# Zeros multiplied while the first weights are awaited, and cross-attention's thirty-two batches as one sequence

## The chip, the cores and the metric

One core of one Trainium2 chip runs the whole program. The metric is the device time of one execution in microseconds (us), as the median of a few executions. The core has five engines that work side by side: TensorE (PE: matrix products and transposes, with its weight loads shown apart as PEld), VectorE (DVE), ScalarE (ACT), GpSimd (POOL) and SyncE (SP, which here only issues transfers, DMAs). Each engine works through its own list of instructions in order and waits on semaphores for the others.

## The reference, cut to what matters

A decoder layer on 32 sequences of 32 rows, 512 wide: cross-attention to a context of 257 keys, then self-attention, then a routed mixture of 8 experts, each behind a layer norm and added to the input. The change touches cross-attention alone:

```python
q_hk = (hidden_q @ Wq.T).reshape(b, s, H, K)            # H = 16 heads
q_big = jnp.einsum('bshk,hkq->bshq', q_hk, w_kc_q)
kv_rope = kv_c * cos[None] + _rotate_half(kv_c) * sin[None]
q_r = jnp.einsum('bshq,hqr->bhsr', q_big, W_qr)
k_r = jnp.einsum('bld,hdr->bhlr', kv_rope, W_kr)
attn = jax.nn.softmax(jnp.einsum('bhsr,bhlr->bhsl', q_r, k_r), axis=-1)   # 257 keys
ctx_c = jnp.einsum('bhsl,bld->bhsd', attn, kv_rope)
```

## The kernel before, in words

The program is a row of blocks that follow one another: `prepare`, `cross_attention`, `project_context`, `self_attention`, `moe`. A block starts when every engine has ended the one before.

`prepare` merges the weights Wq, w_kc_q and W_qr into one matrix (`m1`), by four groups of four heads. SP loads the groups in order, each as three transfers (`kcq`, `wqr`, `wq`), with the rows x between them. PE's order is the list `steps`: for a group g the transposes `kcqT` (line 325, 12 of them, copied out by ACT at line 229), the products `m2` (line 332, 24 of 64 columns, copied by DVE) and the products `m1` (line 340, 32 of 64 columns, split by ACT and DVE into a high and a low part); between them the normed rows are turned (`xT`, line 346). Nothing runs on PE before the identity matrix and the first `kcq` have landed. Results go through a ring of 8 PSUM banks.

`cross_attention` works on 4 groups of 8 batches, so batch n is (i, b) with n = 8i + b. For one batch, step by step: `sc`, the scores of 4 head groups (PE, 12 matmuls; DVE takes the maxima, ACT the exponentials); `rc`, the reciprocal of the sums on DVE (line 629), after which POOL writes the weights of the last key, `end` (line 564, 128 x 4), and scales the 256 other weights (line 566); `aT`, the transposes of the weights (line 706, 8 on PE, then ACT and DVE split them); `av`, the products with the keys (6 of 512 columns on PE), which DVE adds to the last key's share and writes out (line 639). `aT` and `av` of a batch stand two steps behind its `sc` (LAG = 2), and `attn` has three buffers. The queries of the next group are made in between: `qr` (12 matmuls of 256 columns) one per step, and the last two `qr` and all `qp` (line 663) at the end of a group.

The 257th key does not fit the 128-row tiles. Its weight has to reach all 128 partitions: SP stores `end` to DRAM (line 510, 128 pieces of 16 bytes, row p holding the 4 head groups of (head, row) pair p) and reads the 2 KB back to every partition (`end_all`, line 515). DVE's line 639 then reads `end_all` with a stride of 4 floats, since the PSUM bank has the head group outermost.

SP's list in this block is, for n = 0 to 31: store the output of batch n-2 (line 505, waits until line 639 has ended for it); at the first batch of a group but the last, load the keys of the next group (line 376, 8 transfers); then `share_end(n)`: wait for `end`, store it, wait until it has landed, read it back. One thing at a time, in that order.

At the end of a group the kernel before drains: `aT` and `av` of the group's last two batches run among the last `qr` and the `qp` of the next group, before the next group's first `sc`, and its first two steps have no `aT` and `av`.

Of the kernel before, what the change touches and what calls it, by code (L numbers as in the profile page):

```python
# [21 lines left out]
F32 = mybir.dt.float32  # L22
F32R = mybir.dt.float32r
I32 = mybir.dt.int32
U32 = mybir.dt.uint32
ALU = mybir.AluOpType
# [3 lines left out]
P = 128  # L30
# [95 lines left out]
def prepare(nc, A, sh):  # L126
# [11 lines left out]
    with ExitStack() as ctx:  # L138
# [19 lines left out]
        last_a, last_b = sb("last_a", [B, DC]), sb("last_b", [B, DC])  # L158
        NB = 8
        ring = [ctx.enter_context(nc.psum_tensor(f"p_ring{n}", [P, BANK], F32)) for n in range(NB)]  # L160
# [4 lines left out]
        ready, hi_done, free, kcqT_done = sem("ready"), sem("hi"), sem("free"), sem("kcqT_done")  # L165
        xn_done, dve_chain, last_done = (sem(n) for n in ("xn_done", "dve_chain", "last_done"))

# [18 lines left out]
        with nc.Block() as block:  # L186
# [61 lines left out]
            def _(dve):  # L248
# [9 lines left out]
                def norm(t):  # L258
                    if t >= 2:
                        dve.wait_ge(ready, job["xT", t - 2] + 1)  # L260
                    ln.apply(t, xn[:, t % 2], x[:, t]).then_inc(xn_done, 1)

                for s in steps:
                    if s == ("m2", NG - 1):
# [42 lines left out]
            @block.tensor  # L307
            def _(pe):
                pe.wait_ge(ident_in, 16)
                for s in steps:  # L310
                    if s not in job:
                        continue
                    n = job[s]
                    bank = ring[n % NB]
# [83 lines left out]
def cross_attention(nc, A, sh):  # L398

    with ExitStack() as ctx:  # L400
# [42 lines left out]

        def late_ranks(i):

            return queries(i, 0) + [("qr", i, PAIRS - 2), ("qr", i, PAIRS - 1)] + queries(i, 1)

        def keys(i, k):
# [8 lines left out]
        for i in range(SG):  # L457
            more = i + 1 < SG
            for b in range(GB):
                if b >= LAG:  # L460
                    steps += probs(i, b - LAG)
                steps += [("sc", i, b)]
                if more and b < SLOTS:
                    steps += [("qr", i + 1, b)]
                if b >= LAG:
                    steps += [("av", i, b - LAG)]
                if b == 1:
                    steps += keys(i, 1)
                if more and b == 5:
                    steps += keys(i + 1, 0)  # L470
                k, ahead = divmod(b, BT)
                this = ("rope", i, 1) if k == 0 else ("rope", i + 1, 0)
                next_ = ("rope", i + 1, 0) if k == 0 else ("rope", i + 1, 1)
                if this[1] < SG:
                    steps += [[(*this, 2), (*this, 3)], [], [(*this, 4)], []][ahead]
                if next_[1] < SG:
                    steps += [[], [(*next_, 0)], [], [(*next_, 1)]][ahead]
                steps += [("rc", i, b)]
            a, z = GB - LAG, GB - 1
            if more:  # L480
                steps += probs(i, a) + queries(i + 1, 0) + [("qr", i + 1, PAIRS - 2), ("av", i, a)] + queries(i + 1, 1)
                steps += [("qr", i + 1, PAIRS - 1)] + probs(i, z) + queries(i + 1, 2) + [("av", i, z)] + queries(i + 1, 3)
            else:
                steps += probs(i, a) + [("av", i, a)] + probs(i, z) + [("av", i, z)]

# [9 lines left out]
        with nc.Block() as block:  # L495
            @block.sync
            def _(sp):
# [9 lines left out]
                def share_end(n):  # L507
                    u = n % BUFS
                    sp.wait_ge(end_done, n + 1)
                    sp.dma_start(sh.end_dram[n], end[:, u]).then_inc(end_out[u], 16)  # L510
                    if n >= BUFS:
                        sp.wait_ge(free, job["av", *divmod(n - BUFS, GB)] + 1)
                    sp.wait_ge(end_out[u], 16 * (n // BUFS + 1))
                    row = sh.end_dram[n].rearrange("p g -> (p g)").unsqueeze(0).to_broadcast([P, 4 * P])
                    sp.dma_start(end_all[:, u], row).then_inc(end_in[u], 16)
# [85 lines left out]
            def _(dve):  # L601
                for s in steps:
# [27 lines left out]
                    elif s[0] == "aT":  # L630
                        split_lo(nc, aT_lo[:, s[3]], bank[:, :], aT_hi[:, s[3]]).then_inc(free, 1)
                    elif s[0] == "av":
                        _, i, b = s
                        n = nth(i, b)
                        if n >= OUTS:
                            dve.wait_ge(out_done[n % OUTS], 16 * (n // OUTS))
                        dve.wait_ge(end_in[n % BUFS], 16 * (n // BUFS + 1))

                        nc.vector.scalar_tensor_tensor(
                            out[n % OUTS].rearrange("p (g h s) -> p g h s", g=4, h=4),  # L640
                            end_all[:, n % BUFS].rearrange("p (h s g) -> p g h s", h=4, g=4), sh.lastT[:, n:n + 1],
                            bank[:, :].rearrange("p (g h s) -> p g h s", g=4, h=4), ALU.mult, ALU.add).then_inc(free, 1)

# [985 lines left out]
def decoder_layer(nc, A):  # L1629
    with ExitStack() as ctx:  # L1630
# [3 lines left out]
        sh = Shared()  # L1634
        sh.end_dram = nc.dram_tensor("last_key_weights", (B, P, 4), F32, kind="Internal").ap()
        sh.ctx_dram = nc.dram_tensor("ctx_out", (NT, P, BT, H * S), F32, kind="Internal").ap()
# [62 lines left out]
```

## Time and profile before

| | us |
|---|---|
| median of 3 executions (1125.94 to 1131.32) | 1131.27 |
| profiled execution | 1136.73 |
| its span, first to last instruction | 1135.0 |
| `prepare` in that span | 0 to 60.8 |
| cross-attention, from its start into the first scores of the last group | 60.8 to 236.2 |
| the rest of its last group | 236.2 to 285.2 |
| everything behind it | 285.2 to 1135.0 |

In the span PE is busy 1025.6 us (90%), DVE 602.9, ACT 387.8, POOL 335.0. The page prints the span in 40 slices; the row PEclk gives the granted TensorE clock in tenths of the full 2.4 GHz. A timeline row reads: start, duration, engine, line, operation, output <- inputs, count, and in brackets the engine's idle time ahead of it with what ended that. Rows that repeat are merged, so a row with x12 covers twelve instructions.

### The profile page before, as it was taken

How to read it: one execution, taken by the hardware profiler on the slowest of the kernel's cores; microseconds unless marked ns; L12 is line 12 of the kernel's file. 1: busy time of each engine (PE TensorE's matmuls, PEld its weight loads, DVE VectorE, ACT ScalarE, POOL GpSimd, SP SyncE). 2: the span in 40 equal slices, each digit the busy share in tenths (PEclk: the TensorE clock that was granted, in tenths of full speed). 3: DMA queues.
4: the chain of work that ended last, by engine and by line, in shares of the span. 5: the costliest groups of instructions: out<-in, count | busy, mean ns of one | idle time of the engine just before them, and what ended most of it. 6: DMA issues, size and time to landing. Idle time of an engine off the chain costs nothing. (4 is left out here: it accounts for less than half of the span.)

```text
span 1135.0 us, 15725 instructions
## 1 busy us (share of the span) xinstructions
PE 1025.6 (90%) x5747; PEld 859.0 (76%) x5748; DVE 602.9 (53%) x1022; ACT 387.8 (34%) x734; POOL 335.0 (30%) x256
## 2 busy tenths in 40 slices
PE   7999999986699969999999987667999999999995
PEld 7988888875468857878787876656888888888884
DVE  2647787885543334473736466441266545557361
ACT  2346666664232121120202111331255425344240
POOL 0238685842010000000000000342254552556261
PEclk9999999999799988999999999568999999999999
DMA  9413433323742131101011001932156653666200
GB/s 331 127 38 84 108 92 107 99 69 105 280 162 87 37 121 47 39 27 37 22 47 38 1 1 31 390 120 107 40 180 209 204 193 117 207 224 233 84 23 15
DMA packets 76148, 127.23 MB, mean 112 GB/s; under 512 B 12375, under 2 KB 25399, under 8 KB 75072
## 3 DMA queue, kind: packets, MB, share of 16 engines
q1 hardware_dynamic: 70176, 111.84, 29.7%
q0 software_dynamic: 4880, 12.59, 3.4%
q10 hardware_dynamic: 1040, 2.10, 0.5%
q8 instruction: 33, 0.54, 0.2%
q14 instruction: 19, 0.16, 0.1%
HBM read 112.03 MB, written 17.89 MB: 114 GB/s over the span
## 5 line engine op out<-in xcount | busy, mean ns | idle before, releaser
L64 PE MATMUL f_up<-f_w_hi,f_xT_lo 128*128 128x512 f32 x320 | 129.5, 405 | 1.4 <-DVE f_xT_lo L59 1.4
L66 PE MATMUL f_up<-f_w_hi,f_xT_hi 128*128 128x512 f32 x320 | 125.8, 393 | 0.0
L65 PE MATMUL f_up<-f_w_lo,f_xT_hi 128*128 128x512 f32 x320 | 125.6, 392 | 0.0
L1231 POOL TENSOR_TENSOR f_w_lo<-f_raw,f_w_hi 128x2048 fp32r<-128x2048 f32 x19 | 101.5, 5368 | 56.4 <-ACT f_w_hi L1329 56.4
L1329 ACT CAST f_w_hi<-f_raw 128x2048 fp32r<-128x2048 f32 x48 | 91.8, 1916 | 35.4 <-PE f_up L66 18.4
L1231 DVE TENSOR_TENSOR f_w_lo<-f_raw,f_w_hi 128x1024 fp32r<-128x1024 f32 (+1 forms) x57 | 99.8, 1781 | 3.1 <-issue 1.9
L954 POOL COPY s_v<-s_v_all 128x1024 f32<-128x1024 f32 x4 | 4.2, 1042 | 322.1 <-PE s_ring L66 322.1
L597 ACT ACTIVATE x_attn<-x_score,x_negmax 128x257 f32<-128x257 f32 x128 | 59.0, 475 | 49.5 <-DVE x_negmax L625 49.4
L59 DVE TENSOR_TENSOR f_hT_lo<-f_hT,f_hT_hi 128x512 fp32r<-128x512 f32 x40 | 27.6, 691 | 90.1 <-ACT f_hT_hi L1343 90.1
L1343 ACT CAST f_hT_hi<-f_hT 128x512 fp32r<-128x512 f32 x40 | 23.5, 587 | 140.5 <-PE f_hT L1577 140.5
L64 PEld LDWEIGHTS f_up<-f_w_hi,f_xT_lo 128*128 128x128 f32 x320 | 60.8, 190 | 13.2 <-DVE f_xT_lo L59 1.8
L66 PEld LDWEIGHTS f_up<-f_w_hi,f_xT_hi 128*128 128x128 f32 x320 | 60.6, 189 | 13.3
L65 PEld LDWEIGHTS f_up<-f_w_lo,f_xT_hi 128*128 128x128 f32 x320 | 60.8, 190 | 11.4
L64 PE MATMUL f_y_bank<-f_w_hi,f_hT_lo 128*128 128x512 f32 x160 | 62.4, 390 | 1.5 <-DVE f_hT_lo L59 1.5
L66 PE MATMUL f_y_bank<-f_w_hi,f_hT_hi 128*128 128x512 f32 x160 | 62.5, 391 | 0.0
L65 PE MATMUL f_y_bank<-f_w_lo,f_hT_hi 128*128 128x512 f32 x160 | 62.3, 389 | 0.0
L566 POOL TENSOR_TENSOR x_attn<-x_attn,x_recip 128x1024 f32<-128x1024 f32 x32 | 60.6, 1895 | 0.0
L64 PE MATMUL s_ring<-s_woT_hi,s_o_lo 128*128 128x512 f32 x128 | 51.9, 405 | 2.3 <-DVE s_o_lo L59 2.3
L64 PE MATMUL o_acc<-o_wm_hi,o_c_lo 128*128 128x512 f32 x128 | 50.5, 394 | 1.7 <-DVE o_wm_lo L59 1.7
L64 PE MATMUL s_ring<-s_xT_hi,s_wqT_lo 128*128 128x512 f32 x128 | 51.9, 406 | 0.0
L65 PE MATMUL o_acc<-o_wm_lo,o_c_hi 128*128 128x512 f32 x128 | 50.5, 395 | 0.0
L66 PE MATMUL o_acc<-o_wm_hi,o_c_hi 128*128 128x512 f32 x128 | 50.5, 394 | 0.0
(281 smaller groups left out, 2533.2 us busy)
## 6 DMA issues: line engine op xcount, KB each, us to landing
f_raw<-in_w SPq DMA_DIRECT2D x32, 1024.0 KB, 5.0
f_raw<-in_ffn_wo SPq DMA_DIRECT2D x16, 1024.0 KB, 7.6
x_end_all<-last_key_weights SPq DMA_DIRECT2D x32, 256.0 KB, 3.4
o_raw<-ctx_out SPq DMA_DIRECT2D x8, 1024.0 KB, 4.8
ctx_out<-ctx_tile SPq DMA_DIRECT2D x22, 256.0 KB, 3.9
p_wq<-in_Wq SPq DMA_DIRECT2D x4, 1024.0 KB, 10.1
x_raw<-in_ctx SPq DMA_DIRECT2D x32, 128.0 KB, 3.2
o_wo<-in_Wo SPq DMA_DIRECT2D x4, 1024.0 KB, 10.0
```

The costliest lines, as they stand in the source:

```text
L59: return nc.vector.tensor_tensor(out, value, hi.bitcast(F32), ALU.subtract)
L64: nc.tensor.matmul(out, lhs_lo, rhs_hi, start=first, stop=False)
L65: nc.tensor.matmul(out, lhs_hi, rhs_lo, start=False, stop=False)
L66: return nc.tensor.matmul(out, lhs_hi, rhs_hi, start=False, stop=last)
L566: nc.gpsimd.tensor_tensor(attn[:, at, :, 0:LC * P], attn[:, at, :, 0:LC * P], recip[:, at].unsqueeze(2).to_broadcast([P, 4, LC * P]), ALU. ...
L597: nc.scalar.activation(attn[:, n % THREE, g], score[g][:, 0:L], ACT.Exp, bias=negmax[:, n % THREE, g:g + 1], accum_out=total[:, n % THREE, ...
L954: nc.gpsimd.tensor_copy(v[:, :, :], v_all[:, :, j * P:(j + 1) * P]).then_inc(v_done, 1)
L1231: return engine.tensor_tensor(w_lo[:, p, at], raw[:, p, at], w_hi[:, p, at].bitcast(F32), ALU.subtract)
L1329: nc.scalar.copy(w_hi[:, p], raw[:, p]).then_inc(hi_done[p], 1)
L1343: nc.scalar.copy(hT_hi[:, u], hT_bank[u][:, :].rearrange("p (q t) -> p q t", q=QH)).then_inc(hT_hi_done, 1)
```

## The change

Three things are edited.

1. `prepare` gets two tiles of zeros, set by DVE at the start, and a PSUM bank for them (the ring has 7 banks instead of 8). PE multiplies zeros 11 times (128x512) before it waits for the identity, and 8 times more before the first `m2`.
2. The steps of cross-attention run through all 32 batches with the same lag: `aT` and `av` of batch n-2 now also stand in the first two steps of a group, behind and between its `sc`, and the end of a group has only the `qr` and `qp` of the next.
3. The last key's weights lie in DRAM as [4][128] instead of [128][4]. The store then writes 512 pieces of 4 bytes; the read back is the same 2 KB to each partition, and line 639 reads it without a stride.

```diff
+        idle_w, idle_x = (ctx.enter_context(nc.sbuf_tensor(f"p_idle_{n}", [P, w], F32R)) for n, w in (("w", P), ("x", BANK)))
-        NB = 8
+        NB = 7
+        idle_bank = ctx.enter_context(nc.psum_tensor("p_idle_bank", [P, BANK], F32))
...
+                nc.vector.memset(idle_w[:, :].bitcast(F32), 0.0).then_inc(idle_set, 1)
+                nc.vector.memset(idle_x[:, :].bitcast(F32), 0.0).then_inc(idle_set, 1)
...
+                def keep_busy(count):
+                    for _ in range(count):
+                        nc.tensor.matmul(idle_bank[:, :], idle_w[:, :], idle_x[:, :], start=True, stop=True)
+                pe.wait_ge(idle_set, 2)
+                keep_busy(11)
                 pe.wait_ge(ident_in, 16)
                 for s in steps:
                     if s not in job:
                         continue
+                    if s == ("m2", 0):
+                        keep_busy(8)
...
-                if b >= LAG:
-                    steps += probs(i, b - LAG)
+                n = GB * i + b
+                if n >= LAG:
+                    steps += probs(*divmod(n - LAG, GB))
                 steps += [("sc", i, b)]
                 if more and b < SLOTS:
                     steps += [("qr", i + 1, b)]
-                if b >= LAG:
-                    steps += [("av", i, b - LAG)]
+                if n >= LAG:
+                    steps += [("av", *divmod(n - LAG, GB))]
...
             if more:
-                steps += probs(i, a) + queries(i + 1, 0) + [("qr", i + 1, PAIRS - 2), ("av", i, a)] + queries(i + 1, 1)
-                steps += [("qr", i + 1, PAIRS - 1)] + probs(i, z) + queries(i + 1, 2) + [("av", i, z)] + queries(i + 1, 3)
-            else:
-                steps += probs(i, a) + [("av", i, a)] + probs(i, z) + [("av", i, z)]
+                steps += queries(i + 1, 0) + [("qr", i + 1, PAIRS - 2)] + queries(i + 1, 1) + [("qr", i + 1, PAIRS - 1)]
+                steps += queries(i + 1, 2) + queries(i + 1, 3)
+        for b in range(GB - LAG, GB):
+            steps += probs(SG - 1, b) + [("av", SG - 1, b)]
...
-                    sp.dma_start(sh.end_dram[n], end[:, u]).then_inc(end_out[u], 16)
+                    sp.dma_start(sh.end_dram[n].rearrange("g p -> p g"), end[:, u], allow_slow_non_contiguous=True).then_inc(end_out[u], 16)
...
-                    row = sh.end_dram[n].rearrange("p g -> (p g)").unsqueeze(0).to_broadcast([P, 4 * P])
+                    row = sh.end_dram[n].rearrange("g p -> (g p)").unsqueeze(0).to_broadcast([P, 4 * P])
...
-                        nc.vector.scalar_tensor_tensor(
-                            out[n % OUTS].rearrange("p (g h s) -> p g h s", g=4, h=4),
-                            end_all[:, n % BUFS].rearrange("p (h s g) -> p g h s", h=4, g=4), sh.lastT[:, n:n + 1],
-                            bank[:, :].rearrange("p (g h s) -> p g h s", g=4, h=4), ALU.mult, ALU.add).then_inc(free, 1)
+                        nc.vector.scalar_tensor_tensor(out[n % OUTS], end_all[:, n % BUFS], sh.lastT[:, n:n + 1], bank[:, :],
+                                                       ALU.mult, ALU.add).then_inc(free, 1)
...
-        sh.end_dram = nc.dram_tensor("last_key_weights", (B, P, 4), F32, kind="Internal").ap()
+        sh.end_dram = nc.dram_tensor("last_key_weights", (B, 4, P), F32, kind="Internal").ap()
```

## Rows read from the trace of the kernel before

**Rows 1.** Busy time by stretch: stretch, its length, each engine's busy time (instructions), PEclk, DMA.

```profile
0.00:60.80 60.80, 51.46 (x313) 50.58 (x314) 26.53 (x65) 19.67 (x36) 7.39 (x10) 1.00 0.65 214
...
81.00:236.20 155.20, 146.33 (x1103) 129.87 (x1102) 121.74 (x253) 102.05 (x307) 110.26 (x94) 1.00 0.35 98
236.20:285.20 49.00, 34.89 (x212) 28.90 (x211) 32.70 (x68) 25.64 (x84) 18.68 (x17) 0.97 0.32 86
```

**Rows 2.** Timeline of PE in `prepare`, 10 to 48 us.

```profile
10.02 5.35 PE L332 MATMUL p_ring<-p_wqr,p_kcqT 128*128 128x64 f32 x24 [0.77 <-ACT p_kcqT L229]
15.16 2.77 PE L325 MATMUL p_ring<-ident,p_kcq 128*128 128x128 f32 x12
17.72 6.93 PE L340 MATMUL p_ring<-p_m,p_wq 128*128 128x64 f32 x32
...
37.99 2.77 PE L325 MATMUL p_ring<-ident,p_kcq 128*128 128x128 f32 x12
```

**Rows 3.** Timeline of PE at the end of `prepare`, 45 to 60.9 us.

```profile
47.17 3.68 PE L340 MATMUL p_ring<-p_m,p_wq 128*128 128x64 f32 x32
50.69 2.84 PE L332 MATMUL p_ring<-p_wqr,p_kcqT 128*128 128x64 f32 x24
...
60.84 0.36 PE L64 MATMUL x_ring<-xT_hi,m_lo 128*128 128x256 f32 x1 [1.67 <-PEq L186]
```

**Rows 4.** Busy time by stretch, three stretches at either clock.

```profile
61.30:64.50 3.20, 3.20 (x17) 3.20 (x16) 0.42 (x1) 0.37 (x1) 0.03 (x1) 0.50 0.34 94
...
266.10:272.00 5.90, 4.04 (x27) 3.37 (x27) 3.69 (x9) 2.89 (x12) 2.05 (x2) 1.00 0.35 93
...
320.70:324.00 3.30, 3.30 (x9) 2.65 (x8) 2.29 (x1) 0.37 (x1) 0.00 (x0) 0.50 0.69 288
```

**Rows 5.** Timeline of PE: gaps ahead of matmuls.

```profile
270.34 0.47 PE L64 MATMUL x_ring<-x_aT_hi,x_kv_lo 128*128 128x512 f32 x1 [1.85 <-DVE x_aT_lo L59]
...
320.34 0.56 PE L64 MATMUL o_acc<-o_wm_hi,o_c_lo 128*128 128x512 f32 x1 [1.69 <-DVE o_wm_lo L59]
```

**Rows 6.** DMA issues: names, engine, count, KB each, us to landing.

```profile
p_kcq<-in_w_kc_q SPq DMA_DIRECT2D x1, 768.0 KB, 11.4
...
p_kcq<-in_w_kc_q SPq DMA_DIRECT2D x1, 768.0 KB, 5.3
...
ident<-in_ident SPq DMA_DIRECT2D x1, 64.0 KB, 1.8
...
f_gate<-in_gate_w SPq DMA_DIRECT2D x1, 16.0 KB, 1.8
```

**Rows 7.** Timeline of SP's issues: start, time to issue, line, names.

```profile
3.38 0.80 SPq L196 DMA_DIRECT2D p_kcq<-in_w_kc_q  x1
...
30.66 0.47 SPq L196 DMA_DIRECT2D p_kcq<-in_w_kc_q  x1
...
126.83 4.46 SPq L376 DMA_DIRECT2D x_raw<-in_ctx  x8
...
136.74 0.34 SPq L510 DMA_DIRECT2D last_key_weights<-x_end  x1
...
259.13 0.32 SPq L515 DMA_DIRECT2D x_end_all<-last_key_weights  x1
...
259.97 0.43 SPq L510 DMA_DIRECT2D last_key_weights<-x_end  x1
264.89 0.32 SPq L515 DMA_DIRECT2D x_end_all<-last_key_weights  x1
```

**Rows 8.** Groups of DVE instructions: line, form, count | busy us, mean ns | idle before.

```profile
L639 DVE SCALAR_TENSOR_TENSOR ctx_tile<-x_end_all,lastT,x_ring 128x512 f32<-128x512 f32 x22 | 25.2, 1145 | 10.7 <-DMA x_end_all<-last_key_weights 7.1 <-PE x_ring L66 3.4
L1490 DVE SCALAR_TENSOR_TENSOR ctx_tile<-f_y_bank,f_weight,ctx_tile 128x512 f32<-128x512 f32 x20 | 14.9, 746 | 65.4 <-DMA ctx_tile<-out,f_id_now 35.2 <-PE f_y_bank L66 30.2
```

**Rows 9.** Timeline of DVE: the add of the last key.

```profile
262.51 1.12 DVE L639 SCALAR_TENSOR_TENSOR ctx_tile<-x_end_all,lastT,x_ring 128x512 f32<-128x512 f32 x1 [1.93 <-DMA x_end_all<-last_key_weights]
```

**Rows 10.** Timeline of PE: transposes of the weights of one batch.

```profile
126.72 1.04 PE L706 MATMUL x_ring<-ident,x_attn 128*128 128x128 f32 x8
```

More of the change, by code:

```diff
@@ L165, in prepare @@
         ready, hi_done, free, kcqT_done = sem("ready"), sem("hi"), sem("free"), sem("kcqT_done")
-        xn_done, dve_chain, last_done = (sem(n) for n in ("xn_done", "dve_chain", "last_done"))
+        xn_done, dve_chain, last_done, idle_set = (sem(n) for n in ("xn_done", "dve_chain", "last_done", "idle_set"))
         def keyless(g):
@@ L442, in queries @@
             return [("qp", i, jj, e) for jj in quads for e in range(2)]
-        def late_ranks(i):
-            return queries(i, 0) + [("qr", i, PAIRS - 2), ("qr", i, PAIRS - 1)] + queries(i, 1)
         def keys(i, k):
@@ L478, in cross_attention @@
                 steps += [("rc", i, b)]
-            a, z = GB - LAG, GB - 1
             if more:
-                steps += probs(i, a) + queries(i + 1, 0) + [("qr", i + 1, PAIRS - 2), ("av", i, a)] + queries(i + 1, 1)
-                steps += [("qr", i + 1, PAIRS - 1)] + probs(i, z) + queries(i + 1, 2) + [("av", i, z)] + queries(i + 1, 3)
-            else:
-                steps += probs(i, a) + [("av", i, a)] + probs(i, z) + [("av", i, z)]
+                steps += queries(i + 1, 0) + [("qr", i + 1, PAIRS - 2)] + queries(i + 1, 1) + [("qr", i + 1, PAIRS - 1)]
+                steps += queries(i + 1, 2) + queries(i + 1, 3)
+        for b in range(GB - LAG, GB):
+            steps += probs(SG - 1, b) + [("av", SG - 1, b)]
         job = numbered(steps, ("qr", "qp", "kT", "aT", "av"))
```

## The prediction

> **What bounds the kernel now.** I read the busy time by stretch first, then PE's timeline in `prepare`, SP's and DVE's in cross-attention, and last the groups of DVE instructions and the landings of the transfers. The reader is to see four things.
>
> First, `prepare` takes 60.8 us and PE is busy for 51.5 of them [rows 1], yet for half that time at the lower of its two clock levels. Twelve `kcqT` transposes take 2.77 us at 15.16 and again at 37.99; 32 `m1` products take 6.93 us at 17.72 and 3.68 at 47.17; 24 `m2` products take 5.35 and 2.84 [rows 2, 3]. The ratio of 1.9 is that of 1.2 to 2.4 GHz. The column of the granted clock reads 1.00 over this stretch; I go by the durations. PE had worked almost without a pause from 10.0 us on before the rate rose, at about 40.5, the end of the transposes of 37.99.
>
> Second, in the first three groups of cross-attention PE is close to its limit: 146.33 us busy of 155.20, so 8.9 us idle [rows 1]. Per batch (24 of them) that is 6.10 us of PE in 6.47 us.
>
> Third, the last group is not bound by PE: 34.89 us busy of 49.0 [rows 1]. There SP's round trip sets the pace. The read back of one batch is issued at 259.13, that of the next at 264.89 [rows 7]: 5.76 us a batch, of which 4.92 lie between the issue of the 2 KB store (259.97) and the read, as the store queues behind the transfers ahead of it. The read of 259.13 is what DVE waits for until 262.51 [rows 9], 3.4 us later, and the reciprocal that makes the next `end` stands behind it on DVE.
>
> Fourth, when a group starts SP spends 4.46 us on issuing the next group's keys, at 126.83; the next `end` is stored only at 136.74 [rows 7], so this costs nothing now.
>
> **The change part by part.** The sum is made on the profiled execution, span 1135.0 and time 1136.73 us. The median of the runs, 1131.27, is 5.5 lower; I take the differences over to it unchanged.
>
> *The zeros.* Eleven matmuls of 512 columns take 0.43 us each at 1.2 GHz (512 / 1.2), 4.7 us together. The first transposes start at 10.02 - 0.77 - 2.8 = 6.45 us, when their weights are in [rows 2], so 11 zeros started before 1.7 us are over by then; the two fills on DVE cost well under that. I expect the clock to be high by about 6 to 8 us, since long rows of dense matmuls raised it elsewhere: it was at 0.50 in 61.3 to 64.5 and in 320.7 to 324.0 with PE busy throughout, and back soon after [rows 4]. Then 12 transposes take 1.4 us, 8 zeros 8 x 0.21 = 1.7, the 24 `m2` 2.84 [rows 3]: 6.45 + 1.4 + 1.7 + 2.84 = 12.4 us. The next transposes need the second `kcq`, issued at 3.38 and landed 11.4 us later [rows 6, 7]: 14.8 us. PE waits 2.4 us, a wait that the kernel before does not have, because there the low clock fills it.
>
> What does a pause do to the clock? After 1.67 us of idle ahead of 60.84 and after 1.69 ahead of 320.34 it was at 0.50 [rows 3 to 5]. After 1.85 ahead of 270.34 it stayed at 1.00 [rows 4, 5]. So a pause of 2.4 us is more likely than not to bring it down, and I take that: from 14.8 on the old course at the old rate. Gained are 15.16 - 14.8 = 0.4 us and about as much again from transposes that still run fast: -0.8 us. If it stays up it is another case (below). The range is from there to a loss of 8 x 0.43 = 3.4 less the 0.77 idle that the zeros fill, +2.6 us, if zeros do not raise the clock at all.
>
> The Trainium skill (TensorE: Matmul & The Clock Gate, section Why this matters for your kernels) warns of longer pauses between bursts than this one, and by that rule the clock would stay up and the sum would be that of the first rival. The two pauses of 1.67 and 1.69 us speak against it.
>
> *One sequence.* Before the last group's first scores PE no longer has two batches of `aT` and `av`: 2 x (1.04 + 6 x 0.23), with 1.04 from [rows 10] and 0.23 as 512 columns at 2.4 GHz and a little, is 4.8 us. That work moves into the group, where 14.1 us of PE are idle. As SP's chain of eight batches starts that much sooner, the end does too: -4.8 us (between 0, if the chain starts no sooner, and this). In the other groups the same work only changes its place; of 8.9 us idle I take 2 back, a share of what the drains and the add on DVE cost (between 0 and 8.9).
>
> Against it: SP's list. The keys' loads stand behind the store of batch n-2, and that now waits for an `av` which runs after the group's first `sc`, not before. So at n = 8 and n = 16 the 4.46 us of issuing [rows 7] fall between that store and a ready `end`, with 1 MB ahead of it in the queues. SP's pace when it has work waiting is 5.76 us a batch, PE's 6.10: SP recovers 0.34 a batch, 2.7 in a group, and misses 1.8 us in each of two groups: +3.5 us. PE meets it as a wait on DVE, where line 639 waits for the read and everything behind it on DVE (reciprocals, the low parts of the queries) with it.
>
> *The last key by head group.* Line 639 takes 1.145 us with its stride; the same operation of the same size without one takes 0.746 [rows 8]. 32 x 0.4 = 12.8 us of DVE, nearly all beside PE; it is in the 2 us above. The store goes from 128 pieces to 512 for the same 2 KB. No row shows pieces of 4 bytes going to DRAM. From below: 512 pieces of 32 bytes landed in 1.8 us (`f_gate`), as did 128 of 512 bytes (the identity) [rows 6], so 0. From above I let the whole 4.92 us between store and read be the price of its 128 pieces, an extreme, and the extra 384 would add 15 us. I take 0.1 us, near the row it resembles. At 0.1 SP's pace is 5.86, it recovers 1.9 a group and misses 2.6 twice, 5.1 in place of 3.5, and the last group's eight round trips add 0.8.
>
> The Trainium skill (DMA: Bandwidth & Descriptors, section Rules for kernel authors) says that a last dimension that is not contiguous becomes one descriptor per element and should be rearranged; that counts against this edit, and is the second rival.
>
> Sum: -0.8 - 2 - 4.8 + 5.1 + 0.8 = -1.7 us, 1131.27 - 1.7 = 1129.6, say 1130.
>
> **The rivals.**
>
> *The clock stays high through the wait* (0.30). For it: the 1.85 us that did no harm. Then `prepare` is bound by its loads. The last `kcq` is issued at 30.66 and lands 5.3 us later, at 36.0 [rows 6, 7]. Behind it stand 1.4 of transposes, 3.68, 2.84, 2 of turns and 3.68 + 0.1 [rows 3]: 49.7, and with the same 1.67 to the next block 51.3 against 60.84: -9.5 in place of -0.8. Total 1131.27 - 9.5 - 0.9 = 1121.
>
> *The store in pieces of 4 bytes is slow* (0.20), the case on the other side. At 0.5 us more per store SP's pace is 6.26, above PE's 6.10: two groups miss 4.46 + 1.3 = 5.8 each, the first 1.3, the last adds 4: -0.8 - 2 - 4.8 + 11.5 + 1.3 + 4 = +9.2, 1140. It decides from about 0.2 us per store (sum zero: 3.5 + 24 x 0.17 = 7.6), and reaches 0.5% at about 0.4. For it: SP's pace is already within 0.34 us of PE's, so each tenth counts 24 times or more. Against it: `f_gate`.
>
> *Zeros do not count* (0.08): the change of `prepare` only adds 2.6, and the sum is +1.7, 1133. Nothing in the profile has zeros to show.
>
> **How the numbers follow.** Forecast 1130 with 0.42; its own range 1124 to 1136, from the 2 us that could be 8.9 and the +5.9 of SP that could be twice that. Range 1117 to 1141: below lies a fifth of the first rival, above half of the second; 0.18 is left out. Faster or slower by over 0.5% (5.7 us, about what a measurement of this kernel can tell from no change): faster 0.10 + 0.25 = 0.35; slower 0.16 of the second rival, 0.05 of the forecast, 0.02 of the others, 0.23; within 0.5% the rest, 0.42.
>
> **What would show it.** The second `kcqT` starts near 14.8 in every case; if its 12 transposes and the 32 `m1` behind it take 1.4 and 3.7 us, the first rival holds, if 2.8 and 6.9 the forecast. The first block then ends near 60 or near 51. In SP's timeline the eight loads of n = 8 stand after the first `end` of that group is ready, and the store to read distance shows the price of 512 pieces against 4.92 and less. DVE should wait for `x_end_all` at line 639 in the second and third group, and line 639 should take 0.75 us. The last group's first store should come about 5 us sooner after the queries. The prediction is wrong if `prepare` shortens by more than 3 us, if reads in the second group follow at under 5.5 us with no DVE wait, or if the store alone takes over 0.3 us longer.

## The result and the profile after

The changed kernel takes 1303.49 us (median of 4 executions, 1299.23 to 1307.26) against 1131.30 us: ratio 1.152, interval 1.146 to 1.159, so 172 us slower. The prediction said 1130, range 1117 to 1141. The second rival's mechanism came, at thirteen times its price.

The profiled execution took 1299.23 us (span 1297.5). Cross-attention, from its first matmul to SP's first issue for the next block, went from 60.84:285.98 to 60.76:449.97, so 225.1 to 389.2 us: 164 us more, and the two profiled executions differ by 162.5. First SP's timeline after, as [rows 7] (start, time to issue, line, names):

```profile
85.01 0.37 SPq L519 DMA_DIRECT2D last_key_weights<-x_end  x1
93.00 0.33 SPq L524 DMA_DIRECT2D x_end_all<-last_key_weights  x1
93.38 0.43 SPq L519 DMA_DIRECT2D last_key_weights<-x_end  x1
104.35 0.33 SPq L524 DMA_DIRECT2D x_end_all<-last_key_weights  x1
...
445.06 0.32 SPq L524 DMA_DIRECT2D x_end_all<-last_key_weights  x1
```

The store of 85.01 has nothing ahead of it. SP waits until it has landed before it issues the read, and that takes 7.99 us; the same store before took 1.43 (85.10 to 86.53). From the first read to the last there are 31 steps in 352.1 us, 11.4 us a batch, where PE's work for one is 6.10 [rows 1]. DVE's groups, as [rows 8], show who pays:

```profile
L648 DVE SCALAR_TENSOR_TENSOR ctx_tile<-x_end_all,lastT,x_ring 128x512 f32<-128x512 f32 x22 | 16.4, 746 | 131.2 <-DMA x_end_all<-last_key_weights 131.2
L648 DVE SCALAR_TENSOR_TENSOR x_more_out<-x_end_all,lastT,x_ring 128x512 f32<-128x512 f32 x10 | 7.5, 746 | 57.7 <-DMA x_end_all<-last_key_weights 57.7
```

The add itself became as fast as forecast (746 ns, before 1145), and waits 188.9 us for the read in place of 11.3. PE is busy for 244.8 us in cross-attention (200.9 before) for the same work: with the new waits between its matmuls the granted clock there averages 0.79 (0.98 before).

Where in the 8 us does the store's time lie? The transfers in the window 84:95, in 40 slices of 0.275 us (busy share of the DMA engines in tenths, GB/s):

```profile
DMA  7100000710000000000000000000000000000000
GB/s 222 35 0 0 0 0 0 6 1 0 0 0 0 0 0 0 0 0 0 0 0 0 0 0 0 0 0 0 0 0 0 0 0 0 0 0 0 0 0 0
```

The first two slices are transfers issued earlier; the pieces move in slices 7 and 8, 85.9 to 86.5 us. Then nothing moves, and the landing is reported 6.5 us later. In the kernel before, the pieces of the same store had moved by 86.1 us, and the read went out at 86.53, 0.4 us later. So the pieces are not slow to send; their completion is late.

`prepare` after, PE's timeline as [rows 2, 3]:

```profile
1.66 5.06 PE L316 MATMUL p_idle_bank<-p_idle_x,p_idle_w 128*128 128x512 f32 x11 [1.66 <-DVE p_idle_x L266]
6.62 1.61 PE L338 MATMUL p_ring<-ident,p_kcq 128*128 128x128 f32 x12
...
9.92 2.79 PE L345 MATMUL p_ring<-p_wqr,p_kcqT 128*128 128x64 f32 x24
15.02 2.83 PE L338 MATMUL p_ring<-ident,p_kcq 128*128 128x128 f32 x12 [2.31 <-DMA p_kcq<-in_w_kc_q]
17.65 6.92 PE L353 MATMUL p_ring<-p_m,p_wq 128*128 128x64 f32 x32
...
60.76 0.36 PE L64 MATMUL x_ring<-xT_hi,m_lo 128*128 128x256 f32 x1 [1.66 <-PEq L188]
```

The clock is high by 6.62 us, PE waits 2.31 us for the second `kcq`, and works at the lower rate behind it: the forecast's course, with 0.08 us gained at its end instead of 0.8.

### The profile page after: what moved, and what is told of

Same layout as the page of the kernel before. It is cut to its first block and busy times, and to the rows that moved or that the text cites. A ratio compares the mean times of both kernels' runs of the same rounds, so it can differ in the third digit from the quotient of the medians.

```text
span 1297.5 us, 15765 instructions
## 1 busy us (share of the span) xinstructions
PE 1070.0 (82%) x5766; PEld 897.8 (69%) x5767; DVE 595.1 (46%) x1024; ACT 391.2 (30%) x734; POOL 333.4 (26%) x256
## 2 busy tenths in 40 slices
DMA packets 88436, 127.23 MB, mean 98 GB/s; under 512 B 24663, under 2 KB 37687, under 8 KB 87360
## 5 line engine op out<-in xcount | busy, mean ns | idle before, releaser
L64 PE MATMUL f_up<-f_w_hi,f_xT_lo 128*128 128x512 f32 x320 | 130.0, 406 | 1.4 <-DVE f_xT_lo L59 1.4
L64 PE MATMUL x_ring<-x_aT_hi,x_kv_lo 128*128 128x512 f32 x64 | 34.9, 545 | 86.4 <-DVE x_aT_lo L59 86.4
L64 PEld LDWEIGHTS x_ring<-x_aT_hi,x_kv_lo 128*128 128x128 f32 x64 | 16.0, 249 | 92.2 <-DVE x_aT_lo L59 90.0
L648 DVE SCALAR_TENSOR_TENSOR ctx_tile<-x_end_all,lastT,x_ring 128x512 f32<-128x512 f32 x22 | 16.4, 746 | 131.2 <-DMA x_end_all<-last_key_weights 131.2
L64 PEld LDWEIGHTS f_up<-f_w_hi,f_xT_lo 128*128 128x128 f32 x320 | 61.1, 191 | 13.2 <-DVE f_xT_lo L59 1.8
L66 PEld LDWEIGHTS f_up<-f_w_hi,f_xT_hi 128*128 128x128 f32 x320 | 60.8, 190 | 13.3
L713 PE MATMUL x_ring<-ident,x_attn 128*128 128x128 f32 x256 | 44.3, 322 | 31.2 <-DVE ctx_tile L648 19.0
L713 PEld LDWEIGHTS x_ring<-ident,x_attn 128*128 128x128 f32 x256 | 37.1, 170 | 39.1 <-DVE ctx_tile L648 20.1
L64 PE MATMUL f_y_bank<-f_w_hi,f_hT_lo 128*128 128x512 f32 x160 | 62.3, 390 | 1.5 <-DVE f_hT_lo L59 1.5
```

The costliest lines, as they stand in the source:

```text
L64: nc.tensor.matmul(out, lhs_lo, rhs_hi, start=first, stop=False)
L66: return nc.tensor.matmul(out, lhs_hi, rhs_hi, start=False, stop=last)
L648: nc.vector.scalar_tensor_tensor(out[n % OUTS], end_all[:, n % BUFS], sh.lastT[:, n:n + 1], bank[:, :], ALU.mult, ALU.add).then_inc(free, 1)
L713: mm = nc.tensor.transpose(bank[:, g * P:(g + 1) * P], attn[:, m % THREE, g, c * P:(c + 1) * P], sh.ident[:, :])
```

## The experiments

Medians differ between chips, so whole runs are compared by their ratio to the kernel before on the same chip. In cross-attention I take the time from its first matmul to SP's last read: 219.8 us before, 384.3 after.

### Which part costs

`e1`: the change without its third part (old store and add). `e2`: the third part alone. `e3`: one sequence alone. `e4`: the zeros alone. Each diff is that part of the change's own.

```diff
- sp.dma_start(sh.end_dram[n].rearrange("g p -> p g"), end[:, u], ...)      # e1: after -> old layout
+ sp.dma_start(sh.end_dram[n], end[:, u])
- (old layout)                                                              # e2: before -> by head group
+ sp.dma_start(sh.end_dram[n].rearrange("g p -> p g"), end[:, u], ...)
```

> The changed kernel with the old layout of the last-key weights (128 pieces of 16 bytes, strided add); zeros and one sequence stay. Theory S (the store in 512 pieces of 4 bytes is the whole loss): the time falls back to where the forecast's other terms put it, -0.8 of the zeros, -2 and -4.8 of one sequence, +3.5 of SP: 1127, within 1120 to 1133; SP's store to read falls from 10 us to about 5, DVE's wait for x_end_all from 189 us to under 25. Rival Q (the queue order of one sequence makes a good part of the loss, the store only makes it visible): over 1150.

> The kernel before with the layout by head group alone. Theory S: nearly all of the loss comes with it, 32 round trips of about 11.4 us against 6.1 to 6.5 us a batch, about 32 x 5 = 160 us: 1290, within 1270 to 1320. Rival Q: the store costs only where one sequence puts the keys' loads behind it, so under 1200 here.

> The kernel before with cross-attention's batches as one sequence alone. Forecast's terms: -4.8 (last group) -2 (the others, of which some belongs to the faster add) +3.5 (SP's key loads ahead of a ready end at n = 8 and 16): 1128, within 1124 to 1134, and DVE waits for x_end_all in the second and third group. Rival: SP's order costs nothing because the end is made later as well: 1124 or below. Rival on the other side: moved batches bring no gain in the last group and SP's order costs all of its 4.46 us twice: 1140.

> The kernel before with the zeros alone (and one bank less in prepare's ring). Forecast: prepare ends within 1 us of before, since the wait for the second kcq lets the clock fall again: 1130.5, within 1128 to 1133, the second kcqT at 14.8 us and slow. Rival: prepare's end does not matter for the next block, or the clock behaves otherwise in another execution, then 1121.

| | ratio (interval) |
|---|---|
| e1, zeros and one sequence | 1.0008 (0.9994 to 1.0023) |
| e2, layout alone | 1.182 (1.179 to 1.185) |
| e3, one sequence alone | 0.9993 (0.9977 to 1.0009) |
| e4, zeros alone | 1.0021 (1.0003 to 1.0040) |

The store is the whole loss; rival Q falls. The layout alone costs 206 us, more than within the change and more than the 160 expected: in e2 SP's reads stand 18.2 to 20.1 us apart where a group starts (281.97 to 302.02), as the drain and the queries come between, and with one sequence 13.7 at most. That makes 20 of the 44 us by which e2's 31 steps are longer; its other steps are longer too (12.1 against 11.2 us on average), and why is open. So with one sequence the store's loss is smaller by 34 us, and by itself one sequence brings nothing that can be measured. In cross-attention it brings 2.5 (e1) and 3.0 us (e3); the forecast's terms without the store's, -2 - 4.8 + 3.5, were -3.3. The zeros alone cost 0.2%, though `prepare` ended at 57.78 in e4's profile, 3.1 us sooner than before; where the time goes, the traces do not settle.

### What makes small pieces late

Six runs of the changed kernel change the pieces, and read back as many bytes of other rows, so that their outputs leave out the last key's weights. The first store, which is alone in the queue, is the price. The times of e5 to e15 in the table are of one execution each.

```diff
- sh.end_dram[n].rearrange("g p -> p g"), end[:, u]
+ sh.end_dram[n, :, :, 0].rearrange("g p -> p g"), end[:, u]       # e5: (B, 4, P, 16), 64 bytes apart
+ sh.end_dram[n, 0:1].rearrange("g p -> p g"), end[:, u, 0:1]      # e6: 128 pieces; e13: 16, e15: 64 of them
+ sh.end_dram[n].rearrange("a p g -> p a g"), end[:, u] as (a g)   # e7: (B, 2, P, 2), 8 bytes each
+ sh.end_dram[n, :, 0:1], end[:, u, 0:1]                           # e14: (B, P, 4), 16 bytes apart
```

> The changed kernel, its 512 pieces of 4 bytes now stored 64 bytes apart instead of side by side. The read back of the same size takes other rows of the context, so this output leaves the last key's weights out; only the price of the store is measured. The first store of cross-attention, which has nothing ahead of it, took 8.0 us from its issue to that of the read (1.43 us for 128 pieces of 16 bytes). Theory P (each piece has its price, wherever it goes): 8.0 us again, cycle of a batch 11 us, time near 1300. Theory L (pieces that lie side by side in DRAM hold each other up, 16 of them in every 64 bytes against 4 before): under 2.5 us, time below 1150.

> The changed kernel, of whose store only one head group is left: 128 pieces of 4 bytes side by side, 512 bytes. The read back takes other rows, and the last key's weights are left out of the output. Theory P (number of pieces): the lone store takes 1.4 us up to a quarter of 8.0, 2.0 us, time near 1130. Theory L (pieces side by side hold each other up, in as many stretches of 64 bytes at once as there are): 16 pieces still fall in each 64 bytes, 8.0 us, time near 1300.

> The changed kernel with its store in 256 pieces of 8 bytes, side by side (two head groups to a piece). The read back takes other rows, and the last key's weights are left out of the output. Theory P: 1.43 us and 128 more pieces at (8.0 - 1.43) / 384 = 17 ns, 3.6 us. Theory L: 8 pieces in each 64 bytes, between 1.43 us for 4 and 8.0 us for 16, by a straight line also 3.6 us. The run gives the price's course; if the store takes over 6 us or under 2, it is neither line.

> The changed kernel, of whose store only 16 pieces of 4 bytes are left, side by side in 64 bytes of DRAM (the read back takes other rows; the last key's weights are left out of the output). Theory L64 (pieces in the same 64 bytes hold each other up, one after the other): the lone store takes 7 to 8 us, as with 128 pieces in 512 bytes (7.8) and 512 in 2 KB (8.0). Rival (the hold-up is of a larger stretch, or of the many pieces in it): 16 pieces are few, under 2 us.

> The changed kernel, whose store holds 128 pieces of 4 bytes that lie 16 bytes apart (the read back takes other rows; the last key's weights are left out of the output). Theory L64: four pieces in each 64 bytes, as before the change with pieces of 16 bytes: 1.4 us for the lone store. Rival (a piece of under 16 bytes is dear by its size): 128 pieces of 4 bytes took 7.8 us side by side, so about that again.

> The changed kernel, of whose store 64 pieces of 4 bytes are left, side by side in 256 bytes of DRAM (the read back takes other rows; the last key's weights are left out of the output). Lone stores so far: 16 side by side 1.34 us, 32 in each 512 bytes 1.43, 64 in each 512 bytes (8-byte pieces, four such stretches) 2.80, 128 in 512 bytes 7.8 and in four such stretches 8.0. Theory L512 (what counts is how many pieces fall in one stretch of some hundred bytes, not how many there are in all): 2.5 to 3.5 us. Rival (two pieces of different partition groups in the same 64 bytes are what is dear, however many pieces there are): 64 pieces are half of 128, about 4 us or more.

| pieces | where | lone store, us | time, us |
|---|---|---|---|
| 512 of 4 B (after) | side by side | 7.99 | 1303 |
| 128 of 4 B (e6) | side by side, 512 B | 7.81 | 1266 |
| 64 of 4 B (e15) | side by side, 256 B | 7.41 | 1220 |
| 16 of 4 B (e13) | side by side, 64 B | 1.34 | 1123 |
| 256 of 8 B (e7) | side by side | 2.80 | 1164 |
| 128 of 16 B (before) | side by side | 1.43 | 1131 |
| 128 of 4 B (e14) | 16 B apart | 1.43 | 1131 |
| 512 of 4 B (e5) | 64 B apart | 1.93 | 1119 |

SP's timeline of e5, e15 and e13, in this order; the read is issued when the store has landed:

```profile
83.00 0.37 SPq L519 DMA_DIRECT2D last_key_weights<-x_end  x1
84.93 0.35 SPq L524 DMA_DIRECT2D x_end_all<-in_ctx  x1
```

```profile
79.84 0.54 SPq L519 DMA_DIRECT2D last_key_weights<-x_end  x1
87.25 0.34 SPq L524 DMA_DIRECT2D x_end_all<-in_ctx  x1
```

```profile
85.29 0.33 SPq L519 DMA_DIRECT2D last_key_weights<-x_end  x1
86.63 0.35 SPq L524 DMA_DIRECT2D x_end_all<-in_ctx  x1
```

Neither the number of pieces (512 cost 1.93 us, 64 cost 7.41) nor their size (e14) nor the number in one stretch of 64 bytes (e13) is the price by itself, nor the count in 512 bytes (64 in e7 and in e15, 2.80 and 7.41). What all the dear ones share is that many 4-byte pieces lie side by side over more than 64 bytes. Theories P and L64 fell, and so did L512; the rival named beside L512 (pieces of different partition groups in the same 64 bytes) is not ruled out by e15's 7.41. A landing is made of sixteen increments of a semaphore, whose times the traces keep: those of e15's store come one after another from 81.39 to 87.24, those of e13's all between 86.43 and 86.61. The cause below that is open.

The Trainium skill (DMA: Bandwidth & Descriptors, section Rules for kernel authors) says that a last dimension with a stride becomes one descriptor per element. The trace agrees: 88436 packets against 76148, 12288 more, which is 32 x 384. But e5 has as many, and its store costs 0.5 us more than before, not 6.6.

### What sets the pace of a batch

With pieces 64 bytes apart, cross-attention took 204.3 us (58.74 to 263.07), 13 less than e1: as much as the add's 32 x 0.4 us, which the prediction held for hidden. `e12` has that add alone, `e11` another order of steps.

```diff
- nc.vector.scalar_tensor_tensor(out ... "p (g h s) -> p g h s", end_all ... "p (h s g) -> p g h s", ...)   # e12, on e1
+ nc.vector.scalar_tensor_tensor(out[n % OUTS], end_all[:, n % BUFS], ...)
-                steps += [("sc", i, b)]                                        # e11, on e10 (below)
                 if more and b < SLOTS:
                     steps += [("qr", i + 1, b)]
+                steps += [("sc", i, b)]
```

> The run with the old layout of the store (zeros and one sequence kept), whose add reads the weights without a stride, as if they lay by head group: the last key's weights come in the wrong order, only the time of the add is changed, 0.40 us per batch. The prediction held these 12.8 us of DVE for hidden beside TensorE. Theory D (a loop of DVE and ACT sets the pace where SP does not): batches of the first group at 4.95 us instead of 5.33, and about 3 us less there; in the other groups SP's round trips of 5.6 us hold, so from the first matmul of cross-attention to the last read 217.4 - 3 to 6 = 211 to 214 us; time 1128. Rival (the add counts everywhere in full): 217.4 - 12.7 = 204.7 us, as with pieces 64 bytes apart, time 1120. Rival (hidden, as predicted): 216 to 217.4 us, time 1132.

> As the run before, and in each batch the next group's product of ranks (qr) stands ahead of the scores instead of behind them, on every engine. Theory D (not TensorE but a loop of DVE and ACT sets the batch's 5.33 us: DVE's add and the low parts of the transposed weights, its first maximum, then ACT's four exponentials and its copy of qr, for which DVE waits 1.27 us; so 0.4 us of the add counted in full, 12.7 us over 32 batches in the run with pieces 64 bytes apart): the copy of qr no longer stands behind the exponentials, the batch falls to what TensorE needs, 4.95 to 5.1 us in the first group, 18 batches by 0.3, 5 us in all: 1123. Rival (TensorE sets the pace, as the prediction read it from its busy time): no change, within 1 us.

DVE's timeline of the kernel before in the first group, and of e11:

```profile
96.30 1.43 DVE L625 TENSOR_REDUCE x_negmax<-x_score 128x1 f32<-128x257 f32 x4
99.00 0.42 DVE L59 TENSOR_TENSOR x_qr_lo<-x_ring,x_qr_hi 128x256 fp32r<-128x256 f32 x1 [1.27 <-ACT x_qr_hi L576]
99.34 1.13 DVE L639 SCALAR_TENSOR_TENSOR ctx_tile<-x_end_all,lastT,x_ring 128x512 f32<-128x512 f32 x1
100.38 0.17 DVE L629 RECIPROCAL x_recip<-x_total 128x4 f32<-128x4 f32 x1
100.46 1.26 DVE L59 TENSOR_TENSOR x_aT_lo<-x_ring,x_aT_hi 128x512 fp32r<-128x512 f32 x2
101.64 1.42 DVE L625 TENSOR_REDUCE x_negmax<-x_score 128x1 f32<-128x257 f32 x4
```

```profile
98.00 1.18 DVE L635 SCALAR_TENSOR_TENSOR ctx_tile<-x_end_all,lastT,x_ring 128x512 f32<-128x512 f32 x1 [0.69 <-PE x_ring L66]
...
103.14 1.17 DVE L635 SCALAR_TENSOR_TENSOR ctx_tile<-x_end_all,lastT,x_ring 128x512 f32<-128x512 f32 x1 [0.68 <-PE x_ring L66]
```

Before, DVE waits for nothing of PE: its one wait is for ACT's copy of `qr`, which stands behind four exponentials that DVE's own maxima release. That loop of 5.34 us (96.30 to 101.64) is the pace. With the ranks first DVE waits for PE instead, and a batch takes 5.14 us. In e12 the adds follow at 4.94 us (93.75, 98.69, 103.63), shorter by the add's whole 0.40. So theory D holds in the first group, and in the third as well, where the adds follow at 4.94 to 4.96 us in e12 and at 5.34 to 5.35 in e1. In the second group, which the key loads start late, e12's DVE meets another wait:

```profile
143.46 0.75 DVE L648 SCALAR_TENSOR_TENSOR ctx_tile<-x_end_all,lastT,x_ring 128x512 f32<-128x512 f32 x1 [0.58 <-DMA x_end_all<-last_key_weights]
149.10 0.75 DVE L648 SCALAR_TENSOR_TENSOR ctx_tile<-x_end_all,lastT,x_ring 128x512 f32<-128x512 f32 x1 [0.60 <-DMA x_end_all<-last_key_weights]
```

There (5.64 us from add to add, and up to 7.2) and in the last group SP's round trip is the pace, and what DVE gains is waited for: the adds of e12 wait 22.4 us for the read, those of e1 14.6. Taken by the last add of each group, e12 is 1.5 and 1.4 us shorter than e1 in the first and third group, and 1.9 and 0.3 longer in the second and the last. So e12's cross-attention took 216.6 us, 0.8 less than e1, where theory D asked for 211 to 214. The sum is the forecast's, that the add is hidden, but by SP in two groups, not by PE in all. e11's took 216.8, 1.8 more than e10's 215.0, where 5 less were expected: three batches of a group take 5.14 us and the fourth 5.5, so that its first group is 0.1 us shorter than e10's. The ratio of e12, 0.9930 (0.9897 to 0.9962), lies further below e1's than 0.8 us; the two ran on different chips, and that rest is open.

e5's 13 us take both a cheaper add and a cheaper store. `e14`, with e5's add and read back but 128 pieces 16 bytes apart, took 214.7, so about 10 of them are the store's. Alone, that store is 0.5 us dearer than the old one. Behind the first group, with other transfers about, e5's takes 3.4 us to the read on average, e14's 4.0; why is open.

### The key loads, and the waits in `prepare`

`e8` (on e1) and `e10` (on e3) move the key loads ahead of the store of batch n-2; `e9` (on e8) adds zeros ahead of two more waits.

```diff
+                    if b == 0 and i + 1 < SG: load_keys(i + 1, 0); load_keys(i + 1, 1)    # e8, e10
                     if n >= LAG: store(n - LAG)
-                    if b == 0 and i + 1 < SG: load_keys(i + 1, 0); load_keys(i + 1, 1)
+                    if s == ("kcqT", 1, 0): keep_busy(12)                                 # e9
+                    if s == ("kcqT", 3, 0): keep_busy(14)
```

> Zeros and one sequence with the old layout, and SP issues the next group's keys ahead of the store of batch n-2 at n = 8 and n = 16, while the queries run. Theory K (the forecast's term: the key loads behind that store cost 3.5 us, as SP starts the group late and the first end stands behind 1 MB): 1132.7 - 3.5 = 1129, read to read in the second group near 5.3 instead of 5.6 us, DVE's wait for x_end_all down from 14.6 to under 10 us. Rival: SP catches up in the group's slack anyway, within 1 us of 1132.7.

> The kernel before with one sequence and the keys' loads first, no zeros, old layout. Theory K: 3.5 us below one sequence alone (1131.3), 1128; rival: as that, 1131. Beside the run with zeros it shows again what the zeros as they are bring: by the run of zeros alone +2 us, by the forecast -0.8.

> The kernel of the run before (loads first), with 12 more zeros ahead of the second kcqT and 14 ahead of the fourth, so that TensorE does not stand still for these weights. Theory C (the pause of some 2 us lets the clock fall): the second kcqT and the m1 behind it take 1.5 and 3.7 us, the first matmul of cross-attention comes at 51 to 53 us instead of 60.7, the time 8 us below the run before, 1121. Rival F (the clock also falls without a pause, at a moment that changes from execution to execution): prepare ends between 53 and 61 us and the times spread over several us, 1125 or above.

Ratios, all on one chip: e8 0.9951 (0.9930 to 0.9971), e10 0.9930 (0.9902 to 0.9958), e11 0.9919 (0.9887 to 0.9951), e9 0.9911 (0.9876 to 0.9946). SP's timeline of e3 and then of e10 at n = 8:

```profile
126.52 0.34 SPq L501 DMA_DIRECT2D ctx_out<-ctx_tile  x1
126.90 4.37 SPq L376 DMA_DIRECT2D x_raw<-in_ctx  x8
131.32 0.46 SPq L506 DMA_DIRECT2D last_key_weights<-x_end  x1
```

```profile
125.18 4.02 SPq L376 DMA_DIRECT2D x_raw<-in_ctx  x8
131.22 0.36 SPq L501 DMA_DIRECT2D ctx_out<-ctx_tile  x1
131.63 0.43 SPq L506 DMA_DIRECT2D last_key_weights<-x_end  x1
```

In e3 the loads hold SP for 4.4 us between the store it waited for and the `end`, as the forecast had it; in e10 they are out during the queries. Counted from the block's first matmul (54.02 and 58.70), this `end` goes out 77.3 us into the block in e3 and 72.9 in e10. Theory K holds in the sum: cross-attention falls from 216.8 to 215.0 us (e10) and from 217.4 to 214.6 (e8), 1.8 and 2.8 of the 3.5 us. Its signs came in part: e8's step into the second group falls from 14.8 to 9.9 us, but DVE still waits 11.6 us for the read, where under 10 was expected, and the steps within that group do not fall (5.7 us on average, 5.4 in e1). The ratios fell by more (0.6%) than that, on another chip than e1 and e3; I go by the trace.

e9's `prepare`, PE's timeline:

```profile
12.26 3.02 PE L316 MATMUL p_idle_bank<-p_idle_x,p_idle_w 128*128 128x512 f32 x12
15.12 1.53 PE L342 MATMUL p_ring<-ident,p_kcq 128*128 128x128 f32 x12
16.48 3.68 PE L357 MATMUL p_ring<-p_m,p_wq 128*128 128x64 f32 x32
```

With the wait filled the clock stays high and cross-attention starts at 52.30 us (theory C, and the first rival's 51.3), in `e16` below at 52.31. But the moment of the rise is not fixed: with no zeros at all `prepare` ended at 60.84 (before), 60.56 (e2), 59.52 (e11), 58.70 (e10) and 54.02 us (e3), with zeros as in the change between 53.2 and 64.9. The averages are 58.7 us without zeros (5 profiles) and 58.8 with them (11): as they stand in the change, the zeros bring nothing. The length of a pause does not settle it: after 1.81 us (e2) and 2.31 us (after) the clock had fallen, after 1.97 us (e3) and 2.21 us (e6) it had not. And in the run `e17` below it fell after 1.89 us that no zeros fill, so that `prepare` ended at 57.67. A single profile says little of the zeros; e9 against e8 gives -0.4%, with intervals that overlap.

The Trainium skill (TensorE: Matmul & The Clock Gate, section Why this matters for your kernels) warns of idle gaps between bursts that are longer than these, so by it the clock would have stayed up. The trace differs: it was low behind pauses of 1.81, 1.89 and 2.31 us.

### Is the layout worth anything with large pieces?

Both versions stand on e9 and turn `end` so that the store sends 4 pieces of 512 bytes: `e16` by four 32x32 transposes on DVE, `e17` by one transpose on PE. `e17` also issues the keys at another place, which no run separates from the turning.

```diff
+ nc.vector.transpose(end_turned[:, at], end[at, :])               # e16, 4 per batch, and the end itself on DVE
+ nc.tensor.transpose(bank[0:4, 0:P], end[:, m % BUFS], ident)     # e17, behind the ranks of the next batch
+ nc.vector.tensor_copy(end_turned[:, :], bank[0:4, 0:P])
+ sp.dma_start(sh.end_dram[n], end_turned[...])
```

> The version with one sequence, loads first and the waits of prepare filled with zeros (ratio 0.991 to before), and the layout by head group reached in another way: DVE makes the end itself and turns it by four transposes of 32 by 32, so that the store goes out in 4 pieces of 512 bytes and the add reads without a stride. Nothing is left out. Theory W (the layout was worth its gain, only the pieces were wrong): the lone store takes at most 1.4 us, SP's read to read falls from 5.7 to about 5 us in the groups after the first, 18 to 24 batches by 0.3 to 0.7: 5 to 12 us less, ratio 0.980 to 0.987. Rival (five more small operations per batch on DVE, 0.1 us each by the reciprocal's spacing, and its wait for the store ahead eat up the 0.4 us of the add and lengthen the loop of DVE and ACT): ratio 0.991 or above.

> The version with one sequence, loads first and the waits of prepare filled with zeros (ratio 0.991 to before), with the layout by head group reached by TensorE: it turns the end of batch n-1 (one transpose, 128 by 4) behind the ranks of batch n, DVE copies the 4 by 128 result, the store goes out in 4 pieces of 512 bytes and the add reads without a stride; the keys are issued ahead of the last store of a group. Nothing is left out. Theory W (the loop of DVE and ACT and SP's round trip set the pace): DVE's loop is 5.33 - 0.40 + 0.10 to 0.20 = 5.0 to 5.1 us, SP's round trip with a 1.2 us store is no limit, so batches of 5.1 to 5.3 us in every group against 5.33 in the first and 5.7 in the others: 24 x 0.5 = 10 us less in cross-attention, 213 to 203 to 207 us, ratio 0.982 to 0.987. Rival (the ring of four banks, which now has five jobs a batch, or the transpose, which waits for the end from GpSimd, makes TensorE wait): batches of 5.7 us or more, ratio 0.991 or above.

e16: 1.0086 (1.0059 to 1.0112). e17: 0.9851 (0.9817 to 0.9884), 1119.11 us, 1.5% less than the kernel before. SP's timeline of e16, DVE's of e16 (first group), DVE's of e17 and then of e9 (second group):

```profile
130.37 0.36 SPq L521 DMA_DIRECT2D ctx_out<-ctx_tile  x1
131.65 0.28 SPq L526 DMA_DIRECT2D last_key_weights<-x_end_turned  x1
132.91 0.34 SPq L531 DMA_DIRECT2D x_end_all<-last_key_weights  x1
```

```profile
91.77 0.42 DVE L59 TENSOR_TENSOR x_qr_lo<-x_ring,x_qr_hi 128x256 fp32r<-128x256 f32 x1 [1.27 <-ACT x_qr_hi L588]
...
93.24 0.89 DVE L653 STREAM_TRANSPOSE x_end_turned<-x_end 32x32 f32<-32x32 f32 x4
...
98.05 0.42 DVE L59 TENSOR_TENSOR x_qr_lo<-x_ring,x_qr_hi 128x256 fp32r<-128x256 f32 x1 [1.27 <-ACT x_qr_hi L588]
```

```profile
141.41 0.42 DVE L59 TENSOR_TENSOR x_qr_lo<-x_ring,x_qr_hi 128x256 fp32r<-128x256 f32 x1 [1.27 <-ACT x_qr_hi L596]
141.75 0.27 DVE L632 COPY x_end_turned<-x_ring 4x128 f32<-4x128 f32 x1
141.95 0.73 DVE L663 SCALAR_TENSOR_TENSOR ctx_tile<-x_end_all,lastT,x_ring 128x512 f32<-128x512 f32 x1
...
146.54 0.42 DVE L59 TENSOR_TENSOR x_qr_lo<-x_ring,x_qr_hi 128x256 fp32r<-128x256 f32 x1 [1.28 <-ACT x_qr_hi L596]
```

```profile
139.48 1.14 DVE L652 SCALAR_TENSOR_TENSOR ctx_tile<-x_end_all,lastT,x_ring 128x512 f32<-128x512 f32 x1
144.81 1.13 DVE L652 SCALAR_TENSOR_TENSOR x_more_out<-x_end_all,lastT,x_ring 128x512 f32<-128x512 f32 x1
```

In both the store lands in 1.2 to 1.3 us in most batches (27 of 32 in e16, 28 in e17), in e16 with 256 KB issued 1.3 us ahead of it. That is not shown to be the pieces' doing. Those 256 KB had landed 2.3 us after their issue, at about 132.7, before the read went out, and the old store, too, took 1.45 us where it stood 1.55 behind such a transfer (112.74 in the kernel before). Turned, the `end` goes out later behind the output's store, 1.3 us and more where it had been 0.4 to 0.5 for the most part. Issued 0.48 behind it, e17's last store took 2.94 us, those of e9's last group 3.5 to 5.2.

In e16 DVE never waits for a read, and its loop is the pace: 6.28 us from 91.77 to 98.05, 0.94 more than 5.34, which is the small operations (1.3) less the add's 0.4. In e17 a batch of the second group takes 5.13 us and more (141.41 to 146.54, 5.1 to 5.5 in all), where e9's takes 5.33 (139.48 to 144.81): SP's 5.7 had not ruled there, and nothing is gained. Cross-attention takes 209.4 us to the last read, 3.7 less than e9. By the last add of each group, the first three groups take 3.5 us more than in e9 and the last 7.1 less (36.5 against 43.6); it is in the last that e9's DVE waits for the read, 11.0 of 12.1 us. The expectation was 203 to 207. So theory W holds for the last group alone; that the ratio came out within its 0.982 to 0.987 does not bear out the rest of it.

## Why the prediction was wrong

- **Step that failed: "the store goes from 128 pieces to 512 ... I take 0.1 us".** It measured 6.6 us alone (8.0 against 1.43), and from store to read 10.0 us on average against 3.1 before. It lay within the bounds 0 to 15, but the value was taken from `f_gate`, a read of 32-byte pieces into SBUF [rows 6]; for 4-byte pieces written side by side to DRAM there was no row. The error was to let a row of the other direction pull the value to the lower end, and to let the range reach only to half of a rival at 0.5 us, when the term's upper end, 15 us, counts 24 times or more.
- **SP's pace.** Held: once the store is dear enough, every part of it is paid per batch. Wrong: that SP had 0.34 us to spare, 6.10 less 5.76. The 6.10 spreads the queries between the groups over the batches; within a group the batches follow at 5.34, less than SP's 5.76, and SP has nothing to recover. With 6.6 in place of 0.1 the same sum gives 32 x (5.76 + 6.6 - 6.5) = 188 us; 164 were lost, mainly because the pace became 11.4 us and not 12.4.
- **The zeros.** The course held (fast at 6.62, wait to 15.0, slow behind it), the gain did not: 0.08 us for 0.8, and none over all profiles. That the end of `prepare` hangs on the execution was not seen.
- **One sequence.** The sum held: -2.5 to -3.0 us in cross-attention for -3.3 forecast, and the key loads' 4.4 us stood where they were put (e3, e10). The parts were each too large: 1.8 to 2.8 us for the key loads in place of 3.5, and -4.9 to -5.2 with these loads moved out of the way (e10, e8) in place of -6.8. That they cancel is luck.
- **The add.** 746 ns, as said. It is hidden in the sum (e12), but counts in full in the first and third group and is waited for at SP in the others. "PE is close to its limit" was read from PE's busy time; DVE's own rows showed a loop with ACT that closes without PE.

## What to carry to other kernels

A price that no row shows must be carried into the range at its far end, times the number of trips, above all where the chain it lies on is as long as a batch. Where a small result goes through DRAM in another order, it can be turned on chip so that it leaves in a few long pieces (e17); the turning belongs on an engine that the loop does not wait for, as e16's four transposes on DVE cost more than they gave. Which engine that is, the in-order waits of one batch tell, not the busy share.

## What the runs showed of the hardware

- 64 pieces of 4 bytes, side by side, landed 7.41 us after their issue, 512 of them 64 bytes apart after 1.93. In the changed kernel the bytes had moved 1.5 us after the issue, and the completion came 6.5 us later.
- Directly behind a 256 KB read and a 256 KB store (0.4 to 0.5 us after the latter), a store of 4 pieces of 512 bytes landed in 2.94 us (e17, one batch), of 128 pieces of 16 bytes in 3.5 to 5.2 (e9's last group). Issued 1.3 us behind the 256 KB store, the 4 pieces landed 1.26 us after their issue (e16).
- The same order of work in `prepare` ends between 54.0 and 60.8 us from one execution to the next, by when TensorE's clock is high. In e10 and e11 PE also waits 6.8 and 7.1 us for normed rows, as DVE instructions that take 0.2 us in e3 take 1.2 to 2.3 there.
